# Attention queries as three bf16 parts, and turned one-hots from one comparison per batch

### What does this kernel compute?

```python
def _ga_layer(h, src, dst, Wq, Wk, Wv, Wo, g, b):
    n = h.shape[0]
    q = (h @ Wq).reshape(n, H, DK)
    k = (h @ Wk).reshape(n, H, DK)
    v = (h @ Wv).reshape(n, H, DV)
    e = jnp.sum(q[dst] * k[src], axis=-1) / np.sqrt(DK).astype(np.float32)
    m = jax.ops.segment_max(e, dst, num_segments=n)
    a = jnp.exp(e - m[dst])
    z = jax.ops.segment_sum(a, dst, num_segments=n)
    alpha = a / (z[dst] + 1e-09)
    msg = v[src] * alpha[:, :, None]
    agg = jax.ops.segment_sum(msg, dst, num_segments=n).reshape(n, H * DV)
    out = agg @ Wo
    return _layer_norm(out + h, g, b)
for l in range(Wq.shape[0]):
    h = _ga_layer(h, src, dst, Wq[l], Wk[l], Wv[l], Wo[l], ln_g[l], ln_b[l])
```

### What was edited?

Queries are stored as three bf16 parts (the rounded value, the rounded rest, and the rest of that), made in `project` by ScalarE copies and subtractions on VectorE and GpSimd. The accumulators are cleared bin by bin and no longer at once. In `attend` each pair's query product is three bf16 products into one PSUM region. The turned one-hots come from a broadcast of the batch's 1024 destinations to all partitions by DMA, two buffers deep, and one VectorE comparison with the partition's number; the transposes and their PSUM copies are gone. `build_tables` writes the destinations, turned, to DRAM in bf16.

```diff
@@ build_tables @@
         def _(sp):
...
+            sp.wait_ge(dst_rows_ready, CH)
+            for c in range(CH):
+                n = min(P, K - c * P)
+                sp.dma_start(d.dst_rows[c * P * P:(c * P + n) * P].rearrange("(k e) -> k e", e=P),
+                             dst_rows[0:n, c, :]).then_inc(stored, 16)
...
         def _(dve):
...
+            for c in range(CH):
+                m = min(P, K - c * P)
+                dve.wait_ge(dst_turned, c + 1)
+                dve.tensor_scalar(dst_rows[0:m, c, :], t.ps[3 + c % 2][0:m, 0:P], -1.0, float(P), ALU.max, ALU.min
+                                  ).then_inc(dst_rows_ready, 1)
...
         def _(pe):
...
+            for c in range(CH):
+                m = min(P, K - c * P)
+                if c == 0:
+                    pe.wait_ge(dst_at_ready, 1)
+                    pe.wait_ge(src_kept, 1)
+                if c >= 2:
+                    pe.wait_ge(dst_rows_ready, c - 1)
+                pe.transpose(t.ps[3 + c % 2][0:m, 0:P], t.dst_at[:, c * P:c * P + m], t.ident[:, :]).then_inc(dst_turned, 1)
@@ project @@
+        def part(b, n):
+            return t.q[:, bass.ds(b * (3 * D) + n * D, D)]
 
         @block.vector
...
                 if started(b, 1):
                     o, q = b - 1, 1 - par
-                    dve.wait_ge(query_done, o + 1)
-                    dve.tensor_scalar(t.q[:, bass.ds(o * D, D)], t.ps[2 + q][:, 0:D], 1.0, None,
-                                      ALU.mult).then_inc(query_kept, 1)
+                    dve.wait_ge(high_ready, o + 1)
+                    two_back(dve, low_ready, o)
+                    dve.tensor_tensor(q_rest[:, q, :], t.ps[2 + q][:, 0:D], part(o, 2), ALU.subtract
+                                      ).then_inc(rest_ready, 1)
             over_bins(dve, step, lag=1)
 
         @block.gpsimd
         def _(pool):
-            pool.memset(t.acc[:, :], 0.0)
+            def step(b, par):
+                if started(b):
+                    pool.memset(t.acc[:, bass.ds(b * W, W)], 0.0)
+                if started(b, 2):
+                    o = b - 2
+                    pool.wait_ge(middle_ready, o + 1)
+                    pool.tensor_tensor(q_rest[:, par, :], q_rest[:, par, :], part(o, 1), ALU.subtract
+                                       ).then_inc(last_rest_ready, 1)
+            for b in range(NB + 2):
+                step(b, b % 2)
 
         @block.tensor
...
-                    two_back(pe, query_kept, o)
+                    two_back(pe, rest_ready, o)
...
         @block.scalar
...
                     act.copy(t.turned[:, par, 0:D], t.ps[par][:, 0:D]).then_inc(turned_copied, 1)
                 if started(b, 1):
                     o, q = b - 1, 1 - par
+                    act.wait_ge(query_done, o + 1)
+                    act.copy(part(o, 2), t.ps[2 + q][:, 0:D]).then_inc(high_ready, 1)
                     act.wait_ge(kv_done, o + 1)
...
                     act.copy(kv[:, q, W:KV], t.ps[4 + q][:, D:2 * D]).then_inc(kv_copied, 1)
-            over_bins(act, step, lag=1)
+                if started(b, 2):
+                    o = b - 2
+                    act.wait_ge(rest_ready, o + 1)
+                    act.copy(part(o, 1), q_rest[:, par, :]).then_inc(middle_ready, 1)
+                if started(b, 3):
+                    o, q = b - 3, 1 - par
+                    act.wait_ge(last_rest_ready, o + 1)
+                    act.copy(part(o, 0), q_rest[:, q, :]).then_inc(low_ready, 1)
+            over_bins(act, step, lag=3)
@@ attend @@
         @block.sync
         def _(sp):
+            def load_dst(i, par):
+                if in_loop(i) or i >= 2:
+                    sp.wait_ge(node_edge_ready, i - 1)
+                sp.dma_start(dst_rows[:, par, :], d.dst_rows[bass.ds(i * G * P, G * P)].partition_broadcast(P)
+                             ).then_inc(dst_loaded[par], 16)
+
+            load_dst(0, 0)
+
             def step(i, slot):
+                if in_loop(i) or i + 1 < NBATCH:
+                    load_dst(i + 1, (slot + 1) % 2)
...
         @block.tensor
         def _(pe):
-            def turn_onehots(b, slot, half):
-                pe.wait_ge(onehot_ready, 2 * b + half + 1)
-                if in_loop(b) or 2 * b + half >= 1:
-                    pe.wait_ge(onehot_t_copied, 2 * b + half)
-                for j in range(HG):
-                    mm = pe.transpose(turned_bank[:, j * P:(j + 1) * P], onehot[:, slot, half * HG + j, :],
-                                      t.ident[:, :])
-                mm.then_inc(onehot_turned, 1)
-
-            def query(b, k, j):
+            def query(b, k, j, par):
 
                 bin_ = pe.value_load(t.bins[0:1, bass.ds(k, 1)], min_val=0, max_val=NB - 1)
-                if j % HG == 0:
-                    pe.wait_ge(onehot_t_copied, 2 * b + j // HG + 1)
+                if j == 0:
+                    pe.wait_ge(node_edge_ready, b + 1)
                 if j % 2 == 0 and (in_loop(b) or k >= 4):
                     pe.wait_ge(product_ready, b * (G // 2) + j // 2 - 1)
-                pe.matmul(t.ps[1 + j // 2 % 2][:, j % 2 * D:(j % 2 + 1) * D], onehot_t[:, j // HG, j % HG, :], t.q[:, bass.ds(bin_ * D, D)],
-                          start=True, stop=True).then_inc(query_done, 1)
+                out = t.ps[1 + j // 2 % 2][:, j % 2 * D:(j % 2 + 1) * D]
+                for n in (2, 1, 0):
+                    mm = pe.matmul(out, node_edge[:, par, j * P:(j + 1) * P], t.q[:, bass.ds(bin_ * (3 * D) + n * D, D)],
+                                   start=n == 2, stop=n == 0)
+                mm.then_inc(query_done, 1)
...
         @block.scalar
...
-            def copy_turned(b, half):
-                act.wait_ge(onehot_turned, 2 * b + half + 1)
-                if in_loop(b) or b >= 1:
-                    act.wait_ge(query_done, (b - 1) * G + (half + 1) * HG)
-                act.copy(onehot_t[:, half, :, :], turned_bank[:, :].rearrange("p (j n) -> p j n", j=HG)
-                         ).then_inc(onehot_t_copied, 1)
...
         @block.vector
...
+            def turn_onehots(b, par):
+                dve.wait_ge(dst_loaded[par], (b - par) * 8 + 16)
+                if in_loop(b) or b >= 2:
+                    dve.wait_ge(query_done, (b - 1) * G)
+                dve.sem_inc(node_edge_waited, 1)
+                dve.tensor_scalar(node_edge[:, par, :], dst_rows[:, par, :], t.lane[:, :], None, ALU.is_equal
+                                  ).then_inc(node_edge_ready, 1)
...
             def step(i, slot):
                 for j in range(G):
...
                     if j % 2 == 0 and has_pair(s - MESSAGE):
                         message(batch_of(i, j, MESSAGE), *place(slot, j, MESSAGE))
+                    if j == 6 and has_batch(i):
+                        turn_onehots(i, slot % 2)
@@ program @@
-        with nc.sbuf_tensor("queries", [P, NB * D], F32) as t.q:
+        with nc.sbuf_tensor("query_parts", [P, NB * 3 * D], BF16) as t.q:
```

More of the change, by code:

```diff
@@ L345, in build_tables @@
         masks_ready = sem("masks_ready")
+        dst_at_ready = sem("dst_at_ready")
+        src_kept = sem("src_kept")
+        dst_turned = sem("dst_turned")
+        dst_rows_ready = sem("dst_rows_ready")
+        dst_rows = sb("dst_rows", [P, CH, P], BF16)
         bins_counted = sem("bins_counted")
@@ L370, in _ @@
             sp.wait_ge(xloaded, 16)
-            sp.wait_ge(stored, 2 * CH * 16)
+            sp.wait_ge(stored, 3 * CH * 16)
         @block.gpsimd
@@ L379, in _ @@
             pool.iota(tile_no[:, :], [[P, CH]], base=0, channel_multiplier=1, **f).then_inc(consts, 1)
+            pool.iota(t.lane[:, :], [[0, 1]], base=0, channel_multiplier=1, **f).then_inc(consts, 1)
             pool.iota(halves[:, :], [[1, NP // 2]], base=0, channel_multiplier=0, **f).then_inc(consts, 1)
-            pool.wait_ge(consts, 5)
+            pool.wait_ge(consts, 6)
             pool.affine_select(out=t.ident[:, :], in_=t.ident[:, :], compare_op=ALU.not_equal, fill=1.0,
@@ L401, in _ @@
             dve.memset(t.acc[:, :], 0.0)
-            dve.wait_ge(consts, 9)
+            dve.wait_ge(consts, 10)
             dve.tensor_copy(t.halves[:, :], halves[:, :])
@@ L436, in _ @@
             dve.wait_ge(tables_done, 1)
-            dve.tensor_tensor(t.dst_at[:, :], t.ps[4][:, 0:K], base[:, :], ALU.add)
-            dve.tensor_copy(t.src_i[:, :], t.ps[3][:, 0:K])
+            dve.tensor_tensor(t.dst_at[:, :], t.ps[4][:, 0:K], base[:, :], ALU.add).then_inc(dst_at_ready, 1)
+            dve.tensor_copy(t.src_i[:, :], t.ps[3][:, 0:K]).then_inc(src_kept, 1)
+            for c in range(CH):
[3 more added lines that the diff above has]
+                                  ).then_inc(dst_rows_ready, 1)
             for c in range(CH):
@@ L516, in _ @@
         def _(pe):
-            pe.wait_ge(consts, 9)
+            pe.wait_ge(consts, 10)
             pe.wait_ge(pairs_ready, 1)
@@ L1149, in project @@
         kv_done = sem("kv_done")
```

(22 more changed lines are left out.)

### What did one profiled run look like?

One profiled execution on the slowest core, in us unless ns is written; L12 is line 12 of the kernel. 1 busy time (PEld: TensorE's weight loads), 2 busy tenths in 40 slices (PEclk: granted clock), 3 DMA queues, 4 the chain that ended last, 5 costly groups with the idle time before them and its releaser, 6 DMA issues. The chain is left out here.

```text
span 4342.2 us, 78107 instructions
## 1 busy us (share of the span) xinstructions
PE 3443.5 (79%) x14647; PEld 2117.3 (49%) x14648; DVE 2930.2 (67%) x7447; ACT 1768.5 (41%) x4270; POOL 1710.1 (39%) x1890
## 2 busy tenths in 40 slices
PE   3888889588888873887777777777878778598997
PEld 2444444344444451655444444554445444497444
DVE  5666666766666646288888888558888888623445
ACT  0666666366666632333233332233333332133232
POOL 1776666177666600254444441044544443000000
PEclk7999999899999996888889888788998998699999
DMA  3444444144444410354444442155545553002662
GB/s 92 145 156 146 139 138 146 62 146 149 146 145 141 138 39 30 115 153 137 138 130 141 136 132 65 44 151 142 142 134 141 144 142 103 28 18 54 153 165 67
DMA packets 256131, 513.99 MB, mean 118 GB/s; under 512 B 116369, under 2 KB 152774, under 8 KB 255814
## 3 DMA queue, kind: packets, MB, share of 16 engines
q0 software_dynamic: 106496, 330.67, 27.0%
q1 hardware_dynamic: 145808, 177.22, 12.7%
q10 hardware_dynamic: 3510, 3.20, 0.2%
HBM read 395.92 MB, written 115.03 MB: 118 GB/s over the span
## 5 line engine op out<-in xcount | busy, mean ns | idle before, releaser
L1365 POOL DMA_INDIRECT rows<-dram_kv,index x832 | 788.8, 948 | 318.8 <-issue 234.2
L644 PE MATMUL bank<-src_onehot_a,dst_onehot_a 128*128 128x512 fp8e4 (+1 forms) x3640 | 853.3, 366 | 0.0
L1431 PE MATMUL bank<-rows,edge_node 128*128 128x264 f32 x1664 | 636.7, 469 | 94.0 <-DVE acc L1634 90.6
L656 PE MATMUL bank<-rows,onehot_a 128*128 128x257 f32 (+1 forms) x1664 | 550.1, 413 | 183.0 <-DVE acc L750 160.2
L750 DVE TENSOR_TENSOR acc<-bank,acc 128x257 f32 (+1 forms) x832 | 352.4, 424 | 473.0 <-PE bank L656 387.8
L1388 PE MATMUL bank<-queries,node_edge 128*128 x1664 | 624.7, 463 | 46.9 <-issue 23.6
L644 PEld LDWEIGHTS bank<-src_onehot_a,dst_onehot_a 128*128 128x128 bf16 x3640 | 351.5, 100 | 349.1 <-issue 35.6
L620 POOL DMA_INDIRECT rows<-dram_x,index x416 | 430.8, 1036 | 159.2 <-issue 115.3
L620 POOL DMA_INDIRECT rows<-in_x,index x416 | 426.5, 1025 | 159.3 <-issue 114.4
L656 PEld LDWEIGHTS bank<-rows,onehot_a 128*128 128x128 f32 x1664 | 292.0, 195 | 379.1 <-DVE acc L750 285.8
L1388 PEld LDWEIGHTS bank<-queries,node_edge 128*128 128x128 f32 x1664 | 303.4, 216 | 264.1 <-issue 242.2
(11 more groups left out here) (279 smaller groups left out, 4301.6 us busy)
## 6 DMA issues: line engine op xcount, KB each, us to landing
dram_edge_counts<-row_counts SPq DMA_DIRECT2D x104, 800.0 KB, 4.2
acc<-dram_edge_counts SPq DMA_DIRECT2D x50, 800.0 KB, 4.5
rows<-dram_kv,index POOLq DMA_INDIRECT x832
dram_kv<-kv_out SPq DMA_DIRECT2D x50, 260.0 KB, 2.0
masks<-dram_segment_masks SPq DMA_DIRECT2D x104, 96.2 KB
rows<-in_x,index POOLq DMA_INDIRECT x416
rows<-dram_x,index POOLq DMA_INDIRECT x416
dram_x<-x SPq DMA_DIRECT2D x50, 128.0 KB, 1.7
```

The lines of the kernel that those rows point to most:

```text
L644: mm = pe.matmul(counts(c), dst_onehot[:, ring, n, :], src_onehot[:, ring, n, :].bitcast(F8)[:, edges(c)], start=c in ON_DVE and n == 0, s ...
L656: pe.matmul(part, onehot[:, j // HG, j % HG, :], t.rows[:, slot, j, 0:cols], start=True, stop=True, skip_group_check=True).then_inc(part_d ...
L1365: pool.indirect_dma_start(t.rows[:, slot, j, :], None, d.kv, bass.IndirectOffsetOnAxis(t.index[:, slot, j:j + 1], 0)).then_inc(gathered[sl ...
L1431: pe.matmul(t.ps[3 + j % 2][:, 0:W], onehot[:, slot, j, :], t.rows[:, slot, j, 0:W], start=True, stop=True).then_inc(part_done, 1)
```

### How long did it take before?

| | |
|---|---|
| time, median of 3 runs | 4353.26 us (4347.75 to 4354.64) |
| profiled execution's own time | 4343.99 us |
| its span | 4342.2 us |
| PE busy | 3443.5 us (79%) |
| PEld busy | 2117.3 us (49%) |
| DVE busy | 2930.2 us (67%) |
| ACT busy | 1768.5 us (41%) |
| POOL busy | 1710.1 us (39%) |
| mean granted clock of PE | 0.898 |

### Faster or slower?

Slower: a run takes 4.4% more time than it did.

The changed kernel takes 4542.32 us in the median (4540.49 to 4544.34, 4 runs) against 4350.51 us before (4343.59 to 4354.64, 4 runs): a ratio of 1.0443 with a 95% interval of 1.0425 to 1.0461. The profiled span is 4540.8 us against 4342.2.

What follows compares the result with a forecast made beforehand. It took TensorE to pace the projection before, a chain across engines after, and VectorE to be busier in the attention. 4353 + 135 (projection) + 20 (attention) + 5 (tables) = 4513 us, range 4425 to 4590.

Steps and rivals of the forecast that it cites:

- The chain in the projection: Projection of node bins: engines waiting in turn make the period 5.5 us, 2.7 more for each of 50 bins, plus 135 us.
- Half of VectorE's 54 us of waits for the queries: Attention: relieving TensorE and ScalarE returns at most VectorE's 54 us of query waits; half was counted as recovered.
- The comparison was to cost 47 us: Attention: comparing 1024 elements adds an estimated 0.45 us to VectorE per batch, 47 us over 104 batches.
- plus 20 was forecast: Attention, both layers: the added comparison, 47 us, less half of the recovered query waits, gives plus 20 us.
- VectorE is the engine whose work bears on the attention: Attention: VectorE was taken as the busier engine, 331 of 400 us against TensorE's 313.
- The table stage: Table stage: turning and storing the destinations adds an estimated 5 us.
- The way to a faster kernel: Attention: TensorE's release mostly removes VectorE's idle time, some 250 us, ending near 4285 us; faster by over 0.2%: chance 0.12.

### Why was the prediction right on the side and the size, and where its terms were off?

The main cause of the slowdown is the order of work in the projection of queries, keys and values. VectorE's first subtraction for one bin waits for ScalarE's last copy of an older bin, ScalarE makes that copy behind the key and value copies, and VectorE prepares the next bin's input only after the subtraction, so TensorE stood still until the whole round had passed. The two projections grew from 83.1 and 82.4 us to 166.0 and 166.9, that is by 167.4 of the 198.6 us between the profiled spans (4342.2 and 4540.8 us). With nothing altered but the subtraction put one bin later in VectorE's program, they took 82.9 and 81.6 us again and the kernel 4376.05 us instead of 4542.32.

Point by point:

- **The chain in the projection was forecast at plus 135 us; it cost 167.** The mechanism was right: the period became the sum of TensorE's step, four ScalarE copies, the subtraction and the input copy.
- **Half of VectorE's 54 us of waits for the queries was to come back in the attention; none did.** This step failed: the wait is 54.5 us after the change. Nearly all of it is one halt in each turn of the loop over batches. These 22 halts took 52.6 us before and 71.1 after, 74.2 with one query product in place of three, and 52.8 with the comparison left out from the third batch of each layer on. So they did not follow the work that was taken from TensorE, and the added comparison lengthened them. What ends such a halt is not shown.
- **What the change gave back in the attention came elsewhere, and the forecast did not name it.** With the comparison left out the two attentions took 1685.0 us against 1713.9 before, so the rest of the change is worth about 29 us. Of these, 21.5 lie in layer 0, where VectorE's idle time ahead of the rescaling of the sums, 28.7 us before, was 9.1 in that run, with no releaser named. The 7.4 us in layer 1 are no more than runs of one kernel differ by (4343.59 to 4354.64 us before). How much of the 29 is TensorE's relief stays open; putting the eight transposes back cost 37 us.
- **The comparison was to cost 47 us by its length; it cost 59.** It takes 0.48 us against the estimated 0.45. Leaving it out, with its waits and its count, gave back 0.59 us on each of 100 batches: 32.7 us of VectorE's busy time, 18.3 us of the halts at the turn of the loop and 8.2 us of other idle time. Its length alone is not the price: with 128 elements in place of 1024 it was 0.23 us shorter and the attentions only 3.9 us faster in all, idle time having taken its place. The price was 18.7 us in layer 0 and 40.5 in layer 1; why the layers differ, and what makes the idle time for which the profile names no releaser, stays open.
- **So plus 59 and minus 29 make the measured plus 30 in the attention, where plus 20 was forecast.** That the two are near each other is in part luck: the 27 us that were to come back from the waits did not, and about as much came back from idle time that its sum did not count.
- **That VectorE is the engine whose work bears on the attention was right, but not the whole of it.** With one query product in place of three the kernel took 4546.69 us, no less than 4542.32; with one VectorE instruction less per batch it took 4481.06. But TensorE is no bystander, as the transposes put back show.
- **The table stage was to take 5 us more.** This does not show: the first projection, behind it, begins at 1736.3 us of the span instead of 1736.0.
- **The way to a faster kernel, VectorE's idle time mostly gone, did not come about.** VectorE was busy for 722 of 863 us and 724 of 881 us in the two attentions after the change; its idle time in them was 298.4 us, against 302.5 before.

The forecast of 4513 us was 29 us low. By the stages of the profiled runs the forecast sum is 32 us short in the projection and 10 in the attention, and 4 too high in the rest; the medians lie 6.8 us closer together than the profiled spans, and the forecast started from 4353 us, where the median before is 4350.51.

### What carries over to other kernels?

Before adding an instruction to a loop over several engines, follow each engine's program order round the loop: a wait on the last work of another engine's step, placed ahead of the instruction that feeds the next step, closes a chain, and the period becomes the sum of the engines' times instead of the longest of them. Add the sum up at the low clock as well: TensorE stands still in such a chain, and here most bins took 7 us and not the 5.4 of the high clock. Moving the waiting instruction one iteration later can undo it; here that was worth 166 us, and the projections were as short as before. Work taken from an engine that is not the busiest may buy little: here two of three query products gone bought nothing. Work given to the busiest can cost more than its length: here 59 us for 100 instructions of 0.48 us.

### What did the runs show of the hardware that was not expected?

Taking work from TensorE slowed its clock, and that took back much of the saving in busy time. In the attention of layer 0 before, the clock was 0.88 and TensorE busy for 671 us; after the change 0.76 and 653 us; with one query product instead of three 0.56 and 612 us. The time of the stage hardly followed: 865.6, 862.8 and 864.0 us. A product that stayed as it was shows it, in the pages before, after and with one query product:

```profile
L1431 PE MATMUL bank<-rows,edge_node 128*128 128x264 f32 x1664 | 636.7, 469 | 94.0 <-DVE acc L1634 90.6
```
```profile
L1488 PE MATMUL bank<-rows,edge_node 128*128 128x264 f32 x1664 | 751.8, 544 | 93.1 <-DVE acc L1684 90.0
```
```profile
L1488 PE MATMUL bank<-rows,edge_node 128*128 128x264 f32 x1664 | 933.1, 663 | 121.7 <-DVE acc L1684 118.7
```

It took 469, 544 and 663 ns in the mean, that is 115 and 296 us more in both layers than before, while TensorE's busy time in the two attentions fell by only 41 and 122 us. With the eight transposes put back it took 521 ns, at a clock of 0.82 and 0.79.

One added VectorE instruction per batch lengthened a halt of VectorE at the turn of a loop, from 52.6 to 71.1 us in 22 halts, whether it was long (480 ns) or short (248 ns, 68.6 us); without it they were back at 52.8 us.

VectorE's comparison of bf16 took 480 ns for 1024 elements and 248 ns for 128, so (480 - 248) / 896 = 0.26 ns per element and about 215 ns beside it. In the Trainium skill, the page "VectorE: DVE Perf Modes", section "The perf-mode tier table", allows this form four elements per cycle and gives 693 ns for 2048 elements. By the two lengths measured here, 2048 would take an estimated 745 ns, 52 ns above the page's time; no run here shows that length.
